# Attention scores from stacked 96-row operands that are re-laid through device memory

**Profiler page.** One profiled execution on the slowest core, in us unless ns is written; L12 is line 12 of the kernel. 1 busy time (PEld: TensorE's weight loads), 2 busy tenths in 40 slices (PEclk: granted clock), 3 DMA queues, 4 the chain that ended last, 5 costly groups with the idle time before them and its releaser, 6 DMA issues.

```text
span 3355.2 us, 79312 instructions
## 1 busy us (share of the span) xinstructions
PE 3009.1 (90%) x25344; PEld 2639.2 (79%) x25344; DVE 2561.5 (76%) x5948; ACT 1789.3 (53%) x6982; POOL 1447.2 (43%) x1939
## 2 busy tenths in 40 slices
PE   0007999999999999999999999999999999999998
PEld 0005888888888888888888888888888888888887
DVE  8976777777777777777777777777777777777774
ACT  1004655555555555555555555555555565555653
POOL 3002544444444444444444444444444444444433
PEclk9998999999999999999999999999999999999999
DMA  8741111101110111011101110111011101110110
GB/s 296 240 153 22 23 27 24 27 18 26 24 27 20 24 23 27 21 24 24 27 21 24 24 27 21 24 24 27 20 24 25 26 20 24 24 27 21 24 20 10
DMA packets 115652, 130.11 MB, mean 39 GB/s; under 512 B 13404, under 2 KB 103660, under 8 KB 115204
## 3 DMA queue, kind: packets, MB, share of 16 engines
q1 hardware_dynamic: 99488, 101.84, 13.5%
q0 software_dynamic: 6144, 16.79, 1.7%
q10 hardware_dynamic: 9572, 5.91, 0.6%
HBM read 74.15 MB, written 16.78 MB: 27 GB/s over the span
## 4 chain that ended last, share of the span: by engine, by line
PE 88%; issue 2%; ACT 1%; DVE 1%; POOL 0%; SPq 0%; DMA 0%; POOLq 0%; DVEq 0%; ACTq 0%
PE b_g L848 11%; PE b_g L850 9%; PE b_g L849 9%; PE b_pt L881 7%; PE b_s L849 5%; PE b_s L850 5%; PE b_s L848 5%; PE b_y L848 5%; PE b_y L849 4%; PE b_y L850 4%; PE b_ct L896 4%; PE b_s L867 4%; PE b_m L1016 3%; PE b_m L848 2%; PE b_ct L997 1%
## 5 line engine op out<-in xcount | busy, mean ns | idle before, releaser
L452 ACT ACTIVATE early<-b_s,nm 128x128 f32<-128x128 f32 x2048 | 723.9, 366 | 357.4 <-DVE nm L643 347.3
L371 POOL TENSOR_TENSOR hh_lo<-late,hh_hi 128x256 fp32r<-128x256 f32 x640 | 472.5, 738 | 717.1 <-ACT hh_hi L465 711.0
L848 PE MATMUL b_g<-z2T_hi,gu_w_hi 128*128 128x256 f32 x2560 | 773.8, 302 | 0.0
L850 PE MATMUL b_g<-z2T_hi,gu_w_lo 128*128 128x256 f32 x2560 | 718.0, 280 | 0.0
L849 PE MATMUL b_g<-z2T_lo,gu_w_hi 128*128 128x256 f32 x2560 | 716.5, 280 | 0.0
L367 POOL TENSOR_TENSOR late<-late 128x256 f32<-128x256 f32 x512 | 391.6, 765 | 654.4 <-ACT late L532 332.4
L687 DVE SCALAR_TENSOR_TENSOR late<-late,b_g 128x256 f32<-128x256 f32 x640 | 268.6, 420 | 412.6 <-ACT late L540 410.5
L848 PEld LDWEIGHTS b_g<-z2T_hi,gu_w_hi 128*128 128x128 f32 x2560 | 486.7, 190 | 75.5 <-issue 58.4
L849 PEld LDWEIGHTS b_g<-z2T_lo,gu_w_hi 128*128 128x128 f32 x2560 | 485.5, 190 | 0.0
L850 PEld LDWEIGHTS b_g<-z2T_hi,gu_w_lo 128*128 128x128 f32 x2560 | 484.3, 189 | 0.0
L452 ACT ACTIVATION_READ_ACCUMULATOR early<-b_s,nm 128x1 f32 x2048 | 415.4, 203 | 0.0
(11 more groups left out here) (150 smaller groups left out, 7410.4 us busy)
## 6 DMA issues: line engine op xcount, KB each, us to landing
early<-in_table SPq DMA_DIRECT2D x58, 866.5 KB, 4.4
kbd<-early SPq DMA_DIRECT2D x512, 64.0 KB, 2.5
out<-late SPq DMA_DIRECT2D x64, 256.0 KB, 2.2
late<-in_table,gi POOLq DMA_INDIRECT x128, 2.8
late<-in_down ACTq DMA_DIRECT2D x1, 1024.0 KB
late<-in_gate ACTq DMA_DIRECT2D x2, 512.0 KB
late<-in_up ACTq DMA_DIRECT2D x2, 512.0 KB
late<-in_wq ACTq DMA_DIRECT2D x1, 256.0 KB
```

Source lines behind the costliest of these rows:

```text
L371: pool.tensor_tensor(hh[1][:, u % HBUF, :], hw[:, u % 2, :], hh[0][:, u % HBUF, :].bitcast(F32), ALU.subtract).then_inc(h_lo, 1)
L452: act.activation(pr[:, q % PRS, j, :], b_s[q % 2][:, SEQ * j:SEQ * j + SEQ], ACT.Exp, bias=nm[:, q, j:j + 1], accum_out=sm[:, s, hd:hd + 1 ...
L848: pe.matmul(dst, lhs[0], rhs[0], start=start, stop=False, **kw)
L850: return pe.matmul(dst, lhs[1], rhs[0], start=False, stop=stop, **kw)
```

**Starting point.**

| | us |
|---|---|
| median of 3 runs (3353.4 to 3355.69) | 3354.93 |
| the profiled execution, its own time | 3356.98 |
| its span in the profile | 3355.2 |
| TensorE matmul busy | 3009.1 (90%) |
| VectorE busy | 2561.5 (76%) |
| ScalarE busy | 1789.3 (53%) |
| GpSimd busy | 1447.2 (43%) |
| chain that ended last, TensorE's share | 88% |

**Computes.**

```python
q = (x @ Wq.T + bq).reshape(B, S, N_HEADS, D_K)      # N_HEADS = 16, D_K = 16
k = (x @ Wk.T + bk).reshape(B, S, N_HEADS, D_K)
v = (x @ Wv.T + bv).reshape(B, S, N_HEADS, D_K)
scores = jnp.einsum('bqhd,bkhd->bhqk', q, k) * SCALE
scores = jnp.where(mask, scores, jnp.float32(-10000.0))
attn = jax.nn.softmax(scores, axis=-1) + jnp.float32(1e-09)
ctx = jnp.einsum('bhqk,bkhd->bqhd', attn, v).reshape(B, S, D_MODEL)
return ctx @ Wo.T + bo
...
h = _L0_tok_ref(x, ...)
h = h + _L0_attn_ref(_layernorm(h, axis=-1), ...)
h = h + _L0_ffn_ref(_layernorm(h, axis=-1), ...)
```

**Modification.** The block-diagonal `kbd` is gone. In its place `q_st` and `k_st` are stacked: for each of eight pairs of heads, 32 rows for each of the three terms (high x high, high x low, low x high), 96 rows in all. Rows of K stand block-diagonally for the two heads of a pair. One matmul over 96 rows and 256 columns thus makes all three terms for a pair, and a score step has two of them behind its mask pass.

The stacks are filled through device memory. K's two parts (512 KB) are stored to `k_rows` in slot 9, then read back by six loads of 128 KB; SyncE issues all of them. Q is evicted in slot 9 instead of slot 10, stored to `q_rows` (512 KB) in slot 9 and read back by three loads of 256 KB in slot 10; ScalarE issues these. K's loads wait for K's store and for the last scores of the group before; Q's loads wait for Q's store, on ScalarE itself.

```diff
+PAIRS = HEADS // 2
+TERMS = ((0, 0), (0, 1), (1, 0))
...
-        kbd = sb("kbd", [P, 2, GS, KT, HT, SEQ], F32R)
+        q_st = sb("q_st", [P, PAIRS, GT], F32R)
+        k_st = sb("k_st", [P, PAIRS, 2, GT], F32R)
+        q_rows = nc.dram_tensor("q_rows", (2, KT, P, GT), F32, kind="Internal").ap()
+        k_rows = nc.dram_tensor("k_rows", (2, KT, P, GT), F32, kind="Internal").ap()
...
 SyncE, step:
+                    if later(e):
+                        sp.wait_ge(st_ready, at(e - 1, STACK, STACK))
                     sp.wait_ge(k_ready, at(e, KT, KT))
+                    sp.dma_start(k_rows.rearrange("c t p n -> p (c t) n"),
+                                 kT.rearrange("p c t n -> p (c t) n")).then_inc(k_out, 16)
                     if later(e):
                         sp.wait_ge(s_done, at(e - 1, STEPS, STEPS))
-                    for j in range(HT):
-                        sp.dma_start(kbd[DK * j:DK * j + DK, :, :, :, j, :].bitcast(F32).rearrange("p c s t n -> p (c s t) n"),
-                                     kT[DK * j:DK * j + DK].rearrange("p c s t n -> p (c s t) n")).then_inc(kbd_ready, 16)
+                    sp.wait_ge(k_out, at(e, 16, 16))
+                    for i, (_, part) in enumerate(TERMS):
+                        for b in range(2):
+                            r = 2 * DK * i + DK * b
+                            sp.dma_start(k_st[r:r + DK, :, b, :].bitcast(F32),
+                                         k_rows[part].rearrange("t (u b r) n -> b r (t u) n", b=2, r=DK)[b]).then_inc(st_ready, 16)
...
 ScalarE, step:
-                        if t == 10:
+                        if t == 9:
                             act.wait_ge(q_done, at(e, 1, 1))
+
+                            if later(e):
+                                act.wait_ge(q_out, at(e - 1, 16, 16))
                             for kt in range(KT):
-                                act.activation(qT[0][:, kt, :], b_s[0][:, GT * kt:GT * kt + GT], ACT.Identity,
+                                act.activation(qT[:, 0, kt, :], b_s[0][:, GT * kt:GT * kt + GT], ACT.Identity,
                                                bias=bq_s[:, kt:kt + 1]).then_inc(q_hi, 1)
...
+                    if e is not None and t == 9:
+                        act.wait_ge(q_ready, at(e, KT, KT))
+                        act.dma_start(q_rows.rearrange("c t p n -> p (c t) n"),
+                                      qT[:].bitcast(F32).rearrange("p c t n -> p (c t) n")).then_inc(q_out, 16)
+                    if e is not None and t == 10:
+                        act.wait_ge(q_out, at(e, 16, 16))
+                        for i, (part, _) in enumerate(TERMS):
+                            r = 2 * DK * i
+                            act.dma_start(q_st[r:r + 2 * DK].bitcast(F32),
+                                          q_rows[part].rearrange("t (u r) n -> r (t u) n", r=2 * DK)).then_inc(st_ready, 16)
...
 VectorE, step (Q's low part):
-                        if t == 10:
+                        if t == 9:
...
 TensorE, scores:
-                    pe.wait_ge(q_ready, at(a, KT, KT))
-                    pe.wait_ge(kbd_ready, at(a, KBD, KBD))
+                    pe.wait_ge(st_ready, at(a, STACK, STACK))
...
-                t, heads = c // 2, slice(c % 2 * 4, c % 2 * 4 + 4)
-                m = passes(b_s[q % 2][:], [x[:, t, SEQ * s:SEQ * s + SEQ] for x in qT],
-                           [kbd[:, part, s, t, heads, :].rearrange("p j n -> p (j n)") for part in range(2)], start=False)
+                for i in range(2):
+                    m = pe.matmul(b_s[q % 2][:, GT * i:GT * i + GT], q_st[:, 2 * c + i, SEQ * s:SEQ * s + SEQ],
+                                  k_st[:, 2 * c + i, :, SEQ * s:SEQ * s + SEQ], start=False, stop=(i == 1))
                 m.then_inc(s_done, 1)
```

More of the change, by code:

```diff
@@ L156, in build @@
         rs1, rs2, rs3 = (sb(n, [P, GS]) for n in ("rs1", "rs2", "rs3"))
-        zT, qT = pair("zT", [P, KT, GT]), pair("qT", [P, KT, GT])
-        kT = early_view(2, GS, KT, SEQ)
-        kbd = sb("kbd", [P, 2, GS, KT, HT, SEQ], F32R)
+        zT = pair("zT", [P, KT, GT])
+        qT = sb("qT", [P, 2, KT, GT], F32R)
+        kT = early_view(2, KT, GT)
+        q_st = sb("q_st", [P, PAIRS, GT], F32R)
+        k_st = sb("k_st", [P, PAIRS, 2, GT], F32R)
+        q_rows = nc.dram_tensor("q_rows", (2, KT, P, GT), F32, kind="Internal").ap()
+        k_rows = nc.dram_tensor("k_rows", (2, KT, P, GT), F32, kind="Internal").ap()
         v_s = late_view(GS, D)
@@ L210, in build @@
             "stats2", "mean2", "var2", "rstd2", "z_ready", "hb_ready"))
-        z_posed, zT_hi, zT_ready, k_done, k_hi, k_ready, kbd_ready = (sem(n) for n in (
-            "z_posed", "zT_hi", "zT_ready", "k_done", "k_hi", "k_ready", "kbd_ready"))
-        q_done, q_hi, q_ready = (sem(n) for n in ("q_done", "q_hi", "q_ready"))
+        z_posed, zT_hi, zT_ready, k_done, k_hi, k_ready, k_out, st_ready = (sem(n) for n in (
+            "z_posed", "zT_hi", "zT_ready", "k_done", "k_hi", "k_ready", "k_out", "st_ready"))
+        q_done, q_hi, q_ready, q_out = (sem(n) for n in ("q_done", "q_hi", "q_ready", "q_out"))
         v_done, v_ready, vpad_ready, vs_done, vs_ready = (sem(n) for n in (
@@ L230, in build @@
         ROUTE = 12
-        KBD = 16 * HT
+        STACK = 16 * 3 * len(TERMS)
         W_LOADS = 16 * 28
@@ L308, in _ @@
             pool.memset(p10[:, :, E + 1:E + 2], -2.0).then_inc(consts, 1)
-            pool.memset(kbd[:].bitcast(F32), 0.0).then_inc(consts, 1)
+            pool.memset(k_st[:].bitcast(F32), 0.0).then_inc(consts, 1)
+            pool.memset(q_st[:].bitcast(F32), 0.0).then_inc(consts, 1)
             pool.wait_ge(w_load, W_LOADS)
@@ L505, in step @@
                             if later(e):
-                                act.wait_ge(kbd_ready, at(e - 1, KBD, KBD))
+                                act.wait_ge(k_out, at(e - 1, 16, 16))
                             for kt in range(KT):
-                                act.activation(kT[:, 0, :, kt, :].bitcast(F32R),
-                                               b_s[1][:, GT * kt:GT * kt + GT].rearrange("p (s n) -> p s n", s=GS),
+                                act.activation(kT[:, 0, kt, :].bitcast(F32R), b_s[1][:, GT * kt:GT * kt + GT],
                                                ACT.Identity, bias=bk_s[:, kt:kt + 1]).then_inc(k_hi, 1)
@@ L587, in _ @@
             dve.wait_ge(range_step, 8)
-            dve.wait_ge(consts, 7)
+            dve.wait_ge(consts, 8)
             dve.wait_ge(cleared, 1)
@@ L739, in step @@
                             dve.wait_ge(k_hi, at(e, KT, KT))
-                            dve.scalar_tensor_tensor(kT[:, 1, :, kt, :].bitcast(F32R),
-                                                     b_s[1][:, GT * kt:GT * kt + GT].rearrange("p (s n) -> p s n", s=GS),
-                                                     bk_s[:, kt:kt + 1], kT[:, 0, :, kt, :],
+                            dve.scalar_tensor_tensor(kT[:, 1, kt, :].bitcast(F32R), b_s[1][:, GT * kt:GT * kt + GT],
+                                                     bk_s[:, kt:kt + 1], kT[:, 0, kt, :],
                                                      ALU.add, ALU.subtract).then_inc(k_ready, 1)
@@ L783, in step @@
                             stat2(e)
-                        if t == 10:
+                        if t == 9:
                             for kt in range(KT):
                                 dve.wait_ge(q_hi, at(e, KT, KT))
-                                dve.scalar_tensor_tensor(qT[1][:, kt, :], b_s[0][:, GT * kt:GT * kt + GT],
-                                                         bq_s[:, kt:kt + 1], qT[0][:, kt, :].bitcast(F32),
+                                dve.scalar_tensor_tensor(qT[:, 1, kt, :], b_s[0][:, GT * kt:GT * kt + GT],
+                                                         bq_s[:, kt:kt + 1], qT[:, 0, kt, :].bitcast(F32),
                                                          ALU.add, ALU.subtract).then_inc(q_ready, 1)
@@ L835, in _ @@
             pe.wait_ge(w_lo, 4)
-            pe.wait_ge(consts, 7)
+            pe.wait_ge(consts, 8)
             def pose(x, dst):
```

**After the run.** Run time went up by 7.1%.

| | before | after |
|---|---|---|
| median, us | 3355.1 (3353.4 to 3355.69) | 3592.03 (3587.8 to 3592.95) |
| ratio to before | | 1.0705, 95% interval 1.069 to 1.072 |
| span of the profiled execution, us | 3355.2 | 3589.6 |
| TensorE busy, us | 3009.1 (90%) | 2938.3 (82%) |
| mean granted clock of TensorE | 0.992 | 0.950 |

The kernel became 237 us slower. The score step itself shrank just as forecast. This is the timeline of the kernel after, TensorE, one score step (start us, us, engine, line, operation, out<-in, count); it answers to the first two lines of the earlier trace rows.

A forecast was written before the change was run, and what follows sets the result against it. The prediction took TensorE to bound the steady part unless something else takes over. It summed 240 - 30 (VectorE) - 60 (open wait) - 15 (ScalarE) = 135 us saved, forecasting 3220 us, range 3130 to 3310 us.

The forecast's parts named there:

- TensorE bounds the kernel, what shortens it shortens the kernel: Steady part: TensorE busy 180.92 of 185 us; 512 score steps each falling from 0.93 to 0.46 us save about 240 us.
- VectorE gives back 30 us: Stretch of score steps: VectorE's chains (maximum, copies, gating) sometimes come last, costing 0.5 us a group, 30 us.
- The loads land in 5 to 6 us and leave 1 us of open wait a group: Q and K's round trip: loads take 5 to 6 us behind the stores; open wait 1 us a group, 60 us.
- ScalarE's wait for Q's store costs 15 us: Slot 10: ScalarE waits for Q's store with an FFN unit behind it, costing 15 us.
- The strongest way to slower: the transfers crowd each other and land 5 us late: In some 62 groups, late transfers cost 310 us against 240, giving about 3425 us; chance of slower 0.12.

**Why the prediction was wrong.**

**The main cause.** The change lost 237 us because the round trip of K and Q through device memory cost 285 us, in three places, while the shorter score steps brought 48 us of the 240 forecast. The runs take the change apart, each figure the difference of two medians; the runs without the last row's wait read a fixed operand of zeros for the scores:

| step | us |
|---|---|
| before, to shorter score steps with no transfers (3355.8 to 3307.4) | -48 |
| all stores and loads added, issued by SyncE (to 3362.4) | +55 |
| Q's store and loads issued and waited for by ScalarE (to 3446.9) | +85 |
| the scores wait for the loads (to 3592.0) | +145 |

The largest error of the forecast lies in the first row, and the largest cost in the last. The three costs are not independent, so each holds in this order alone: with K's six loads left out and all else as in the change, ScalarE's wait included, the kernel took 3376.6 us, 215 us less than the change and 69 us more than with no transfers. Most of the 285 us thus needs K's loads in flight.

**"TensorE bounds the kernel, what shortens it shortens the kernel": wrong, and this is the step that failed.** The prediction took TensorE's 180.92 us busy of 185 for proof, and priced the saved passes at 0.47 us a score step and 240 us in all. The price of a step was right: 0.46 us after against 0.93 us before. But in the first four of the eight score slots a second loop had the same period. VectorE's maximum, ScalarE's four exponentials, high part and tanh, VectorE's gate, then the next maximum, each engine in its fixed order, took 3.63 us a slot before the change, and neither engine waited for TensorE in it. With score steps half as long and no transfer at all, VectorE's eight maxima of a group, one for each score step, took 25.46 us from first to last instead of 25.72. Taking the row sums out of ScalarE's exponentials then shortened these slots from 3.63 to 3.35 us and the kernel by 70 us, which shows what paced them once the passes were short. What paces the later score slots (14 us of the 25) was not taken apart; the shorter passes brought 0.26 us there. The chain of waits of the kernel before gave TensorE 88%; it follows one path, and the other loop was as long in these slots. The sign of the second was in the same trace: ScalarE idle 1.54 us for VectorE's maximum and VectorE idle 1.56 us for ScalarE's tanh, in the same slot.

**"VectorE gives back 30 us": the mechanism was near, the size was not.** The prediction saw VectorE at 11.67 of 14.30 us and allowed for its chains now and then. (That stretch holds three score steps, not the four it counted, so 12.9 us were left, not 12.4; nothing hangs on it.) Its busy time did not show the loop across two engines that wait for each other. In the score slots 0.26 us a group were left of the 3.8 us that eight steps saved.

**"The loads land in 5 to 6 us and leave 1 us of open wait a group": mis-sized.** Stores landed in 2.9 and 3.5 us, about as forecast, K's loads in 4.9 us, but Q's loads in 7.5 us. TensorE's waits for loads ahead of the scores added up to 190 us (172.3 us for Q's, 17.4 us for K's), 3 us a group; another 75 us of idle time there stand at the loop's turn, told of below. The cause is crowding: with K's six loads left out, Q's landed in 4.1 us and TensorE waited 17.3 us for them in all. In the turn that was read the transfer engines stood at a share of 1.15 with 162 GB/s while K's loads and then Q's ran. The Trainium skill, "DMA: Bandwidth & Descriptors", section "Issuing engines are not separate DMA queues", says that transfers from different issuing engines run on the same 16 transfer engines and interleave. The trace agrees: Q's loads land in 7.5 us from ScalarE beside K's from SyncE, and in 7.2 us when SyncE issues them all.

The wait's net price is 145 us, not 190; that other engines use part of the pause would explain it and was not tried. Some 40 to 55 us of it at most is TensorE's clock: behind 2.94 us without work its passes of 256 columns followed each other at 0.22 us instead of 0.117 us, and the granted clock over the next 4.4 us was 0.61, a mixture of 1.2 and 2.4 GHz. The prediction did not think of this. With sixteen more mask passes to keep TensorE busy through the wait the mean clock rose from 0.950 to 0.979, and from the first maximum of a group to the second it took 3.76 us instead of 4.38; but the passes cost more than that, and the kernel took 3657.0 us.

**"ScalarE's wait for Q's store costs 15 us": the mechanism was right, the size was 85 us.** ScalarE stands in the loop that paces the kernel. Held until the store landed, 3.6 us after its issue in the turn that was read, and then by the issue of three loads for 1.4 us, it was late with the FFN's high part and tanh, after 2.33 us of idle time. Moving the same transfers to SyncE, with the scores waiting for none of them, took the kernel from 3446.9 to 3362.4 us. The 85 us hold with K's loads in flight; with those left out, all that remains of the round trip, ScalarE's wait and the scores' wait included, cost 69 us.

**"The strongest way to slower: the transfers crowd each other and land 5 us late": right in kind.** It was given 0.12. It needed no 5 us: with a gain of 48 us in place of 240, any of the three costs (55, 85 and 145 us) was enough to end slower.

**What no term held.** The traffic alone, issued by SyncE and waited for by no score, costs 55 us. Once in each turn of the four-times unrolled loop TensorE stands in a wait to which the profile gives no releaser: 24.4 us in 13 waits without the transfers, 25.5 us with K's loads alone left out, 73.1 us with all. In every one of these waits a 16 KB packet of kind "instruction" ends 1.5 to 1.8 us before the wait does. Without K's loads it starts 0.3 to 0.9 us ahead of the wait, with them 1.6 us or more behind its start. The Trainium skill, "Runtime: NRT & Kernel Launch", section "Instruction fetch mechanics", says that a taken branch to code outside the engine's buffer forces a fetch by DMA before execution goes on. The trace agrees in the order of events: packet, then the first pass of the next turn. That the loads hold the packet back rests on K's loads being left out; it was not tried by itself.

**What to carry to other kernels.**

An engine at 98% busy, with 88% of the chain that ended last, need not be the only limit: before pricing a cut, look for a closed loop across the other engines in one period of the schedule (here two engines, each idle some 1.5 us for the other within one slot), and compare its length with the period. A transfer that replaces on-chip work should be priced with everything else that is in flight at that moment, and waited for on an engine that stands in no pacing loop. Where a change has several costs, adding its parts back one at a time to the bare gain prices them; such a sum closes by construction, so take one part out of the whole change as well, as K's loads here (215 us), to see how far the prices hang together.

**What the runs showed of the hardware.**

- Full transfer engines did not mean a steady rate: the records showed a share of 1.03 at 245 GB/s while Q's store and K's loads ran, then 1.15 at 162 GB/s with K's and then Q's loads; of the run's 217040 packets 205036 are under 2 KB, 16476 under 512 B.
- Transfers that no engine's work waits for still cost time: 55 us over the run, nearly all of it in 13 waits of TensorE at the loop's turn, of up to 2.2 us without and up to 6.0 us with the transfers. Each wait ends 1.5 to 1.8 us after a 16 KB packet of the instruction queue, and that packet starts late where the loads run.
- A pause of 2.94 us in TensorE's work was followed, once it had work again, by 3.4 us at a granted clock of 0.5, which is 1.2 GHz. Keeping TensorE busy through the wait brought the mean granted clock from 0.950 to 0.979 and still made the kernel 65 us slower than the change.
- Leaving out the read of the accumulator behind each exponential brought four exponentials of 128 columns from 1.38 us, start to the next instruction's start, to 1.01 us.
